# Delta-rule attention with feed-forward: a substitution of 32 tokens replaced by inverted triangles of 16 tokens in a channel-quadrant layout

### Which function is being tuned?

```python
# conditioned projection
out  = x @ W_base.T + b_base + 2.0 * sum_e cond[b, e] * (x @ As[e].T) @ Bs[e].T
# attention on out
q, k, v = (silu(short_conv(out @ W.T)) for W in (Wq, Wk, Wv))      # 4 taps over the tokens
beta = sigmoid(out @ Wb.T)
q, k = l2norm(q), l2norm(k)                                        # per head
def step(S, inp):                                                  # S: 16 x 16 per head
    q_t, k_t, v_t, b_t = inp
    v_new = (v_t - einsum('bhd,bhdm->bhm', k_t, S)) * b_t[..., None]
    S = S + einsum('bhd,bhm->bhdm', k_t, v_new)
    o_t = einsum('bhd,bhdm->bhm', q_t, S)                          # q is scaled by 16 ** -0.5
    return (S, o_t)
o = o * rsqrt(mean(o * o) + EPS) * o_norm_w                        # per head
x = x + o @ Wo.T
# conditioned map, feed-forward and spikes
w_bot = sum_g cond[b, g] * (weight[g] * mask)
z = x @ w_bot.T + bias
y = square(relu(z @ W_fc.T)) @ W_proj.T                            # 256 -> 1024 -> 256
x = x + mean over 5 steps of a leaky integrator's spikes on y
```

### What was edited?

The substitution of right-hand sides is gone. VectorE instead inverts, ahead of the state and from keys alone, the two triangles of 16 tokens of each window (all heads in lanes, the windows of a chunk together). What then waits for the state is a row of small TensorE products: keys on the state (`old`), the inverse on the difference (`first`), the share of the early half (`carry`), the inverse again on its negative (`second`), with a ScalarE copy of the result after each of the last three, and the state's own product. Channels stand in four quadrants of 32 partitions with two heads each, so all these products are 32x32 tiles on the diagonal of the array; heads are told apart by two masked copies of the keys, made with the activation, instead of 8 of keys and 8 of queries. Keys stay raw: their squares and beta come from one group of products (`gates`), and norm and beta enter as a scale per lane. The answers and the keys are turned by VectorE inside the 32x32 blocks, not by TensorE. GpSimd eliminates nothing any more. The buffers between the steps of the feed-forward are doubled, VectorE and ScalarE get new plans, and ScalarE's is no longer TensorE's.

```diff
     def chunk_of(w):
         return next(c for c, (t0, n) in enumerate(CHUNKS) if t0 <= w * WIN < t0 + n)
+    def windows(c):
+        return range(CHUNKS[c][0] // WIN, sum(CHUNKS[c]) // WIN)
+    def slot(w):
+        return (w + 1) % SLOTS
+    def slots(c):
+        w = windows(c)
+        return slice(slot(w[0]), slot(w[0]) + len(w))
...
+            def turn_scales(c):
+                j = len(windows(c))
+                dve.wait_ge(scale_ready, c + 1)
+                if lane_used[0]:
+                    after(lane_used[0])
+                lanes = lane_scale[:, 0:j, :]
+                heads = key_scale[:, slots(c), :].rearrange("p j x -> p (j x)").rearrange("p (x u) -> p x u", u=1)
+                after(tick(dve.transpose(lanes.rearrange("p j (x u) -> p (j x) u", u=2), heads.broadcast_to([P, j * HEADS, 2]))))
+                scaled[c] = tick(dve.tensor_tensor(
+                    lanes, lanes, const["half_lane"].rearrange("p (u t) -> p u t", u=1).broadcast_to([P, j, WIN]), ALU.mult))
+            scaled = {}
...
+            def read_grid(w):
+                c = chunk_of(w)
+                j = w - windows(c)[0]
+                dve.wait_ge(early_ready, w + 1)
+                if c and j == 0:
+                    after(grid_used[c - 1])
+                src = grams[:, :, 0:WIN].rearrange("p x (j t) -> p t x j", j=2)
+                dve.transpose(grid[:, j, :, :], src).then_inc(grid_read, 1)
...
+            def invert(c):
+                j = len(windows(c))
+                dve.wait_ge(grid_read, windows(c)[-1] + 1)
+                after(scaled[c])
+                if c == 0:
+                    dve.wait_ge(blank_ready, 1)
+                lanes = lane_scale[:, 0:j, :]
+                for i in range(j):
+                    last = tick(dve.tensor_tensor(grid[:, i, :, :], grid[:, i, :, :],
+                                                  lanes[:, i:i + 1, :].broadcast_to([P, HALF, WIN]), ALU.mult))
+                after(last)
+                pitch = NB * SKEW
+                whole = solve[:, MARGIN:MARGIN + j * pitch].rearrange("p (j y) -> p j y", j=j)
+                cells = whole[:, :, 0:HALF * HALF].rearrange("p j (r s) -> p j s r", s=HALF)
+                grid_used[c] = tick(dve.tensor_tensor(cells, grid[:, 0:j, :, 0:HALF], grid[:, 0:j, :, HALF:WIN], ALU.add))
+                after(grid_used[c])
+                flat = whole[:, :, 0:HALF * HALF]
+                after(tick(dve.tensor_tensor(
+                    flat, flat, const["strict"].rearrange("p (u y) -> p u y", u=1).broadcast_to([P, j, HALF * HALF]),
+                    ALU.mult)))
+                nb = j * NB
+                own = solve[:, MARGIN:MARGIN + nb * SKEW].rearrange("p (k y) -> p k y", k=nb)[:, :, 0:BLK * HALF].rearrange(
+                    "p k (j s) -> p k j s", s=HALF)[:, :, :, 0:BLK]
+                rows = solve[:, 0:nb * SKEW].rearrange("p (k y) -> p k y", k=nb)[:, :, 0:BLK * HALF].rearrange(
+                    "p k (j s) -> p k j s", s=HALF)
+                for i in range(BLK - 1):
+                    shape = [P, nb, BLK - 1 - i, HALF]
+                    tmp = low_tmp[:, 0:nb, 0:BLK - 1 - i, :]
+                    after(tick(dve.tensor_tensor(tmp, rows[:, :, i:i + 1, :].broadcast_to(shape),
+                                                 own[:, :, i + 1:BLK, i:i + 1].broadcast_to(shape), ALU.mult)))
+                    after(tick(dve.tensor_tensor(rows[:, :, i + 1:BLK, :], rows[:, :, i + 1:BLK, :], tmp, ALU.add)))
+                diagonal = solve[:, MARGIN:MARGIN + j * pitch].rearrange("p (r y) -> p r y", y=HALF + 1)[:, :, 0:1]
+                done = [tick(dve.memset(diagonal, 1.0))] * j
+                for k in range(1, NB):
+                    n = BLK * k
+                    shape = [P, BLK, n, n]
+                    made = [0, 0]
+                    for i in range(j):
+                        cell = whole[:, i, 0:HALF * HALF].rearrange("p (r s) -> p r s", s=HALF)
+                        part = prod[:, i, 0:BLK * n * n].rearrange("p (r q s) -> p r q s", r=BLK, q=n)
+                        after(done[i])
+                        made[i] = tick(dve.tensor_tensor(
+                            part, cell[:, n:n + BLK, 0:n].rearrange("p r (u s) -> p r u s", u=1).broadcast_to(shape),
+                            cell[:, 0:n, 0:n].rearrange("p (u s) q -> p u q s", u=1).broadcast_to(shape), ALU.mult))
+                    for i in range(j):
+                        cell = whole[:, i, 0:HALF * HALF].rearrange("p (r s) -> p r s", s=HALF)
+                        part = prod[:, i, 0:BLK * n * n].rearrange("p (r q s) -> p r q s", r=BLK, q=n)
+                        after(made[i])
+                        done[i] = tick(dve.tensor_reduce(cell[:, n:n + BLK, 0:n], part, AX_X, ALU.add))
+                if c:
+                    dve.wait_ge(inverse_ready, windows(c)[0])
+                for i in range(j):
+                    after(done[i])
+                    cell = whole[:, i, 0:HALF * HALF].rearrange("p (r u s) -> p r u s", s=HALF, u=1)
+                    shape = [P, HALF, 2, HALF]
+                    made[i] = tick(dve.tensor_tensor(
+                        placed[:, i, :, :].rearrange("p r (h s) -> p r h s", h=2), cell.broadcast_to(shape),
+                        lanes[:, i, :].rearrange("p (u h s) -> p u h s", u=1, h=2).broadcast_to(shape), ALU.mult))
+                lane_used[0] = max(made)
+                for i, w in enumerate(windows(c)):
+                    after(made[i])
+                    if w >= SLOTS:
+                        dve.wait_ge(update_full, w - SLOTS + 1)
+                    last = dve.transpose(inverse[:, slot(w), :, :].rearrange("p x (j t) -> p t (x j)", j=2), placed[:, i, :, :])
+                    last.then_inc(inverse_ready, 1)
+            def right_side(w):
+                dve.wait_ge(old_full, w)
+                dve.wait_ge(vtok_ready, chunk_of(w) + 1)
                 if w >= 2:
-                    after(lower_used[w - 2])
-                dve.transpose(grid.rearrange("p (t g u) -> p t g u", t=WIN, u=2), src).then_inc(lower_raw, 1)
...
-                start = part * HALF if crossed else 0
-                for k in range(part * NB // 2, (part + 1) * NB // 2):
-                    end = BLK * (k + 1)
-                    n = end - start
-                    at = MARGIN + BLK * k * WIN
-                    row = lower[:, w % 2, at:at + BLK * WIN].rearrange("p (u j s) -> p u j s", u=1, j=BLK)[:, :, :, start:end]
-                    made = [0, 0]
-                    for h in range(2):
-                        if done[h]:
-                            after(done[h])
-                        made[h] = tick(dve.tensor_tensor(
-                            prod[:, h, :, :, 0:n], row.broadcast_to([P, MH // 2, BLK, n]),
-                            u[:, half[h], start:end].rearrange("p m (u s) -> p m u s", u=1).broadcast_to([P, MH // 2, BLK, n]),
-                            ALU.mult))
-                    for h in range(2):
-                        after(made[h])
-                        done[h] = tick(dve.tensor_reduce(u[:, half[h], end - BLK:end], prod[:, h, :, :, 0:n], AX_X, ALU.add))
-                lower_used[w] = max(made)
-                if part == 0 and not crossed:
-                    first_done[w] = done
-                    return
-                after(max(done))
...
+            def keep_state(w):
+                dve.wait_ge(state_full, w + 1)
+                if w >= 3:
+                    dve.wait_ge(answer_full, w - 1)
+                dve.tensor_tensor(state[:, (w + 1) % 3, :, :], banks[:, STATE, 0:C].rearrange("p (x y) -> p x y", y=WIN),
+                                  const["own_state"].rearrange("p (u y) -> p u y", u=1).broadcast_to([P, BLOCKS, WIN]),
+                                  ALU.mult).then_inc(state_ready, 1)
...
+            def turn_answers(w):
+                dve.wait_ge(otok_ready, w + 1)
+                if w >= 2:
+                    wait_full(dve, ("x2", w - 2))
+                dve.transpose(oT[:, w % 2, :, :].rearrange("p a x -> p (a x)"), o_tok[:, w % 2, :]).then_inc(turn_ready, 1)
...
+                    act.activation(shaped(v_act[:, slots(c), :, :]), src, ACT.Silu).then_inc(act_ready[i], 1)
+                    return
+                last = act.activation(shaped(kq[:, slots(c), :, i, :]), src, ACT.Silu)
+                if i == 0:
+                    if c == 0:
+                        act.wait_ge(const_loaded, 16)
+                    for h in range(2):
+                        last = act.activation(shaped(key_half[:, h, slots(c), :, :]), src, ACT.Silu,
+                                              scale=const["parity"][:, h:h + 1])
+                last.then_inc(act_ready[i], 1)
...
+            def square(c):
...
-                act.activation(k_sq[:, :, 0:B * n].rearrange("p a (b t) -> p a b t", b=B),
```

(178 more changed lines are left out.)

812 lines of the change are left out of this document (299 added, 513 removed).

### Where does the old version spend its time?

One profiled execution on the slowest core, in us unless ns is written; L12 is line 12 of the kernel. 1 busy time (PEld: TensorE's weight loads), 2 busy tenths in 40 slices (PEclk: granted clock), 3 DMA queues, 4 the chain that ended last, 5 costly groups with the idle time before them and its releaser, 6 DMA issues.

```text
span 285.0 us, 8346 instructions; the slowest of 8 cores (279.3 to 285.0 us)
## 1 busy us (share of the span) xinstructions
PE 220.1 (77%) x3384; PEld 183.5 (64%) x3384; DVE 211.4 (74%) x519; ACT 149.7 (53%) x361; POOL 125.2 (44%) x267
## 2 busy tenths in 40 slices
PE   0596759739869699498595997999897819996882
PEld 0585548527648587357494985798596708986782
DVE  0025449995996999939699999696899997984423
ACT  0345693564954776737393387279741514424240
POOL 0000007444278778462779812467388700325100
PEclk9996886977978979869799999569999975999998
DMA  5997000000000000000000000000000000000000
GB/s 123 330 311 250 2 2 0 2 0 2 3 2 2 3 3 0 0 2 5 2 3 0 3 2 22 0 2 22 5 2 0 21 0 22 3 2 21 18 21 18
DMA packets 3926, 8.81 MB, mean 31 GB/s; under 512 B 688, under 2 KB 2352, under 8 KB 3504
## 3 DMA queue, kind: packets, MB, share of 16 engines
q1 hardware_dynamic: 3888, 8.28, 9.4%
HBM read 7.23 MB, written 1.05 MB: 29 GB/s over the span
## 4 chain that ended last, share of the span: by engine, by line
DVE 33%; PE 30%; POOL 13%; ACT 11%; issue 9%; DMA 2%; SPq 1%; DVEq 0%; ACTq 0%; POOLq 0%
DVE prod L577 10%; DVE acc L469 8%; DVE u_lane L583 6%; PE banks L1184 5%; PE banks L952 3%; POOL lower L291 3%; ACT k_heads L793 3%; PE banks L1173 3%; POOL low_tmp L289 2%; ACT q_heads L804 2%; DMA BsT<-w_bs 2%; PE banks L1154 2%; PE banks L1109 2%; DVE lower L529 2%; PE banks L926 2%
## 5 line engine op out<-in xcount | busy, mean ns | idle before, releaser
L469 DVE SCALAR_TENSOR_TENSOR acc<-pre,col,acc 128x256 f32<-128x256 f32 (+1 forms) x90 | 48.0, 599 | 12.9 <-ACT acc L736 12.9
L577 DVE TENSOR_TENSOR prod<-lower,u_lane 128x64 f32<-128x64 f32 (+7 forms) x128 | 53.8, 460 | 0.7
L583 DVE TENSOR_REDUCE u_lane<-prod 128x16 f32<-128x64 f32 (+7 forms) x128 | 42.7, 373 | 0.0
L1173 PE MATMUL banks<-region,WfcT 128*128 128x128 f32 x256 | 32.5, 289 | 1.7 <-ACT region L870 1.7
L1173 PEld LDWEIGHTS banks<-region,WfcT 128*128 128x128 f32 x256 | 31.7, 205 | 2.3 <-issue 2.3
L952 PE MATMUL banks<-yT,WqkvT 128*128 128x256 f32 (+1 forms) x120 | 29.6, 405 | 1.8 <-ACT yT L707 0.8
L1184 PE MATMUL banks<-region,WprojT 128*128 128x128 f32 x256 | 31.0, 281 | 0.0
L1184 PEld LDWEIGHTS banks<-region,WprojT 128*128 128x128 f32 x256 | 30.0, 196 | 1.2 <-issue 1.2
L952 PEld LDWEIGHTS banks<-yT,WqkvT 128*128 128x128 f32 x120 | 23.5, 237 | 6.9 <-issue 2.9
L804 ACT ACTIVATE q_heads<-qT,cst 128x256 f32<-128x256 f32 x64 | 26.3, 500 | 0.0
L793 ACT ACTIVATE k_heads<-kbT,cst 128x256 f32<-128x256 f32 x60 | 24.7, 496 | 0.7 <-DVE kbT L508 0.6
(11 more groups left out here) (117 smaller groups left out, 444.3 us busy)
## 6 DMA issues: line engine op xcount, KB each, us to landing
region<-w_map SPq DMA_DIRECT2D x1, 2048.0 KB, 10.6
WfcT<-w_fc SPq DMA_DIRECT2D x1, 1024.0 KB, 15.1
WprojT<-w_proj SPq DMA_DIRECT2D x1, 1024.0 KB, 17.0
out<-region SPq DMA_DIRECT2D x8, 128.0 KB, 1.7
WqkvT<-w_qkv SPq DMA_DIRECT2D x3, 256.0 KB, 6.2
xT<-x SPq DMA_DIRECT2D x3, 256.0 KB, 7.3
xT<-x SPq DMA_DIRECT2D x2, 128.0 KB, 5.5
WbaseT<-w_base SPq DMA_DIRECT2D x1, 256.0 KB, 4.4
```

Of the source, the lines that this page charges most:

```text
L469: done[a] = tick(dve.scalar_tensor_tensor(out=part, in0=pre[:, c % 2, s, a * B:(a + 1) * B, k:k + n], scalar=taps[:, s, a, k:k + 1], in1=p ...
L577: made[h] = tick(dve.tensor_tensor(prod[:, h, :, :, 0:n], row.broadcast_to([P, MH // 2, BLK, n]), u[:, half[h], start:end].rearrange("p m ...
L583: done[h] = tick(dve.tensor_reduce(u[:, half[h], end - BLK:end], prod[:, h, :, :, 0:n], AX_X, ALU.add))
L1173: last = pe.matmul(dst[:, f * P:(f + 1) * P], WfcT[:, k, at:at + P], zT[:, k * P:(k + 1) * P], start=(k == 0), stop=(k == CB - 1))
```

### What were the times without the change?

| | |
|---|---|
| time, median of 3 runs | 286.05 us (285.36 to 287.27) |
| time of the profiled execution, and its span | 286.76 us, 285.0 us |
| spans of the 8 cores | 279.3 to 285.0 us |
| mean granted TensorE clock of the slowest core | 0.883 |
| busy on it | TensorE 220.1, VectorE 211.4, ScalarE 149.7, GpSimd 125.2 us |

### Did it help?

Slower: a run takes 11.2% more time than it did.

The kernel after took 318.56 us (median of 4 runs, 318.1 to 320.43), the one before 286.66 us beside it: a ratio of 1.112 (95% interval 1.105 to 1.120), 32 us slower. The prediction was 246 us.

A forecast was written before the change was run, and what follows sets the result against it. The prediction took TensorE and VectorE, each waiting for the other, as the limit. From 285 us it took 34 us of VectorE work and 6 us of hand-overs, giving 245 us; it forecast 246 us, range 230 to 264.

The forecast's parts named there:

- TensorE's term of the sum: TensorE's busy time: 55 us of small products and 7 us of gates come, about 86 us go, leaving about 196 us.
- 3,328 small products: The new 32x32 tile products on TensorE: 11 ns for 16 columns, 20 to 25 ns for wider ones, 55 us estimated.
- the products of the gates: New TensorE products for the gates, estimated at 7 us.
- The term for what goes: On TensorE, old small products, square sums, spreads and transposes go, about 86 us.
- the prediction's terms: ScalarE loses 51.0 us of masked copies and more, gains about 23 us, and does not limit afterwards.
- the chain from state to state: Each window's six product groups, three copies and two VectorE operations: about 7 us, 58 us for eight windows, fitting beside the rest.
- The way to a slower kernel that was named: TensorE stops at each ScalarE hop, inversion costs twice the estimate (114 us): 292 us; slower by over 1% had chance 0.06.

### Why was the prediction wrong?

The step that failed is TensorE's term of the sum. The prediction had TensorE fall from 220 to about 196 us and forecast 246 us; it rose to 258.4 us of busy time, and stops in which its next instructions were not there, 33.9 us, came on top. Together that is 292.3 of the 317.0 us of span, so the kernel took 318.6 us in place of 286.7. Of the 71 us between the forecast and this span 62 are busy time; the other 9 are idle time, 58.6 us where the forecast left 50.

**The main cause: too many TensorE instructions, short ones and one after another.** The new kernel issues 7,508 recorded products in place of 3,384. When four groups of them were issued once per block of 32 columns instead of once per head of 16, with the same columns, the same groups and the same copies, 2,048 recorded products went and the time fell by 48.6 us to 270.0 us, below the kernel before. (That run used the first head's matrix for both heads of a block; it shows what the instructions cost and is no valid kernel.) When instead the columns of one group were halved at the same count, the time stayed at 318.4 us, although the group's busy time fell by 9.5 us. And the old kernel with one of its groups issued four times, 3,072 recorded products more, took 367.1 us in place of 286.3, in one execution.

**How the term was mis-sized.** First, the unit. The prediction counted 3,328 small products and priced one at 11 ns, from a row with 11.4 us for 1,024. That row was 512 products, each recorded twice, as is every f32 product in these traces: 22 ns each. The small products took 96.7 us and not 55. (There were 3,232 of them, as the first window has no products with the state.) The number needed was on the page: heads x sequences x windows is 512. Second, the products of the gates took 16.0 us and not 7 (4.0 + 2.0 us for beta, 6.8 + 3.2 us for the sums of squares). Third, the large products stayed the same in number and shape and rose from 151 to 162 us as sums of their ten groups (the two of the feed-forward from 32.5 to 36.9 and from 31.0 to 33.9 us), at a mean granted clock of 0.773 in place of 0.883. These three errors, 42, 9 and 11 us, add up to 61 of the 62 us. The term for what goes, about 86 us, was right: the rows of the groups that went add up to 86.5 us.

**What had no term at all: the supply of instructions.** In the kernel after, TensorE stops 23 times in the middle of a group, 33.9 us in all and with no semaphore to wait for: 22 times in groups of small products and once in a group of the feed-forward. The kernel before has no such stop. They lie about 127 or 128 recorded products apart or a multiple of it, 256 instructions with the weight loads, and all 23 end 1.2 to 1.6 us behind the end of an instruction transfer of 16 KB. The transfers start at least 3.3 us apart, 4.0 us in the median. The large products of a block of 256 instructions last longer than that (128 of the first feed-forward product 36.9 / 2 = 18.4 us) and hide the transfer; 128 small products of 16 columns last 1.3 to 2 us, of 64 columns 3.0 us, and cannot. The Trainium skill, Advanced Engine Details and Errata, section ISA Cache, gives 128 KB on TensorE, in lines of 16 KB that hold 256 instructions; the distance of the stops and the size of the transfers agree with the line, and no run here shows the 128 KB. The change did take away the waits that it was aimed at: those of TensorE for ScalarE, VectorE and GpSimd fell from 41.4 to 8.8 us. Waits with no releaser in the profile rose from 9.7 to 36.7 us.

**What of the time is which.** In the run with one product per block 34.9 of the 49.0 us of span were busy time and 14.1 idle time. The granted clock of the slowest core was 0.773 in the kernel after, 0.883 before, 0.830 in the run with one product per block and 0.772 in the old kernel with the group issued four times, so it went down with the small products and stops each time. But the clock does not explain the time. In one execution of the kernel after, the medians of the two dies were 0.782 and 0.837, and both had a span of 313.1 us. A core at 0.846 was busy for 14.4 us less than the slowest one at 0.773 and idle for 10.6 us more, 7.0 of them without a releaser. So of what the higher clock gained in the products, half came back as waits for the next instructions and a quarter as other idle time. How much of the 38.3 us of added busy time the lower clock made was not isolated; on the core at 0.846 busy time had grown by 24.7 us (219.3 us in the kernel before, at 0.887).

**What was right and gave nothing.** VectorE fell from 211.4 to 157.8 us and ScalarE from 149.7 to 97.3 us; the direction was right, the sizes were 177 and, by the prediction's terms, about 122. GpSimd fell from 125.2 to 62.5 us. Nor was the chain from state to state the limit, as predicted: with two of its groups of products and two ScalarE copies left out, and so the same number of products as in the run with one product per block, the kernel took 280.9 us and not less than that run's 270.0. But TensorE had 77% of the span before and every other engine's saving was bought with its instructions. The way to a slower kernel that was named, TensorE stopping at each hop through ScalarE and an inversion of twice the cost on VectorE, 292 us, did not happen: TensorE waits 5.8 us for ScalarE in all, and VectorE is busy half of the time.

**The price of one small product.** A small product has a price that up to 32 columns hardly set. With four quadrants side by side, the groups of 16 columns of the kernel after took 11.6 to 14.6 ns for a recorded product (10.4 us / 896 to 14.9 us / 1,024), those of 32 columns there and in the run with one product per block 12.9 to 15.4 ns (6.6 us / 512 to 6.9 us / 448), the one of 64 columns 23.2 ns (23.8 us / 1,024). Within one group of 16 columns, in the old kernel with its group issued four times, it was 9.3 ns at the full clock and 14.9 ns at the half one. The Trainium skill, TensorEngine Tiling (Array Packing), section Instruction Overhead, says that a product has an overhead of some 60 cycles and that one of 1 column lasts as long as one of 60; the rows for 16 and 32 columns agree so far that twice the columns cost far less than twice the time.

### What carries over to other kernels?

Count what a change adds to TensorE in recorded instructions, not in products or columns: check the count of a row against the loops before using its mean, and see the stream as blocks of 256 instructions, weight loads included. Where a block of small products would be over in less than about 4 us, look for a form with fewer products, or put large products between them (the kernel before has its small products in rows of 128 or less among large ones and has no stop, but no run here moved products). Merging two heads in one product took 48.6 us off here, but only by using one head's matrix for both: a form that keeps both matrices has still to be found, and no run shows its time. And do not pay with the busiest engine for savings on three others.

### What did the runs show of the hardware that was not expected?

- A group of 32x32 products of 16 columns issued in one long row (512 recorded products), behind its first stop, ran at 1.9 us for 128 recorded products and then stood still for about 2 us, again and again: half of TensorE's rate, with no wait in the program.
- With fewer instructions the eight cores had granted clocks of 0.830 to 0.909 in place of 0.773 to 0.846; with the group issued four times they had 0.772 to 0.816 in place of 0.875 to 0.905.
- A higher granted clock hardly made the kernel after faster: two dies at 0.782 and 0.837 had the same span of 313.1 us.
- The half clock cost less than twice the time: 14.9 ns for a recorded product of 16 columns against 9.3 ns at the full clock.
- VectorE's instructions of the same shape were faster in the kernel after, in which GpSimd has half the work: the convolution's step on 256 elements took 684 ns before and 478 ns after, the spike count's 585 and 425 ns. No run isolated the cause.
